# One vector product joined to the step before it, and softmax tail marks moved, in a transformer block on eight cores

### What is the reference?

```python
# x: 16 x 2048 x 1024
x = x + attn(layernorm(x))      # 16 heads of 64, softmax, projection
x = x + ffn(layernorm(x))

# ffn, hidden width 4096; q(v) = round(v * 256) / 256
h = q(x @ w1 + b1)
y = interp(h, 33 points of exact GELU on [-4, 4])   # 0 below -4, h above 4
h = q(y)
out = q(h @ w2 + b2)
```

### What was edited?

The second vector product of `act_E6b` moves into the vector step of `act_E56`, behind a drain, and signals once for both. `act_E78` and the reuse of buffers wait for that signal. `act_E6b` and its history go. In attention the four marks of the normalisation move two key tiles earlier.

```diff
@@ -669,7 +669,7 @@
                     emit_st(0, pr == 0)
                     emit_st(1, pr == 0)
                     emit_pv(0)
-                    tmarks = {8: 0, 10: 1, 12: 2, 14: 3}
+                    tmarks = {6: 0, 8: 1, 10: 2, 12: 3}
                     for kt in range(2, NKT):
                         emit_st(kt, False)
                         if kt in tmarks and pending2[0] is not None:
@@ -934,7 +934,6 @@
         e1_hist = {}
         e5_hist = {}
         e6_hist = {}
-        e6b_hist = {}
         e8_hist = {}
 
         def act_E012(h):
@@ -992,10 +991,8 @@
             i = h % 3
             i4 = h % 4
 
-            def ev(sc, i=i, i4=i4, w=e1_hist[(h, "va")], vd=e6b_hist.get(h - 3)):
+            def ev(sc, i=i, i4=i4, w=e1_hist[(h, "va")]):
                 sc.wait_ge(c_v.sem, w)
-                if vd is not None:
-                    sc.wait_ge(c_v.sem, vd)
                 sc.activation(fu5[:, i, :], ft[:, i4, :], AF.Identity,
                               bias=p155[:, 0:1], scale=1.0 / 64.0).then_inc(c_s.sem, 1)
             p.on("scalar", ev)
@@ -1037,30 +1034,20 @@
                 v.tensor_sub(ft[:, i4, :], fji[:, j, :], fgl[:, j, :])
                 v.drain()
                 v.scalar_tensor_tensor(fki[:, i4, :], ft[:, i4, :], 256.0, fu5[:, i, :],
-                                       ALU.mult, ALU.mult).then_inc(c_v.sem, 1)
-            p.on("vector", ev)
-            c_v.n += 1
-            e6_hist[h] = c_v.n
-
-        def act_E6b(h):
-            i = h % 3
-            i4 = h % 4
-            j = h % 2
-
-            def ev(v, i=i, i4=i4, j=j, w=e6_hist[h]):
-                v.wait_ge(c_v.sem, w)
+                                       ALU.mult, ALU.mult)
+                v.drain()
                 v.scalar_tensor_tensor(fu5[:, i, :], fgl[:, j, :], 256.0, fki[:, i4, :],
                                        ALU.mult, ALU.add).then_inc(c_v.sem, 1)
             p.on("vector", ev)
             c_v.n += 1
-            e6b_hist[h] = c_v.n
+            e6_hist[h] = c_v.n
 
         def act_E78(h):
             bi, hm = divmod(h, 32)
             i = h % 3
             j = h % 2
 
-            def ev(sc, bi=bi, hm=hm, i=i, j=j, w=e6b_hist[h],
+            def ev(sc, bi=bi, hm=hm, i=i, j=j, w=e6_hist[h],
                    gg=w2_last_of.get(bi - 2)):
                 sc.wait_ge(c_v.sem, w)
                 if gg is not None:
@@ -1189,7 +1176,6 @@
             if g >= 2 and g - 2 < NG:
                 act_E56(g - 2)
             if g >= 3 and g - 3 < NG:
-                act_E6b(g - 3)
                 act_E78(g - 3)
                 if (g - 3) % NHM == NHM - 1:
                     g_done_of[(g - 3) // NHM] = c_s.n
```

### What does the profiler show before the change?

One profiled execution on the slowest core, in us unless ns is written; L12 is line 12 of the kernel. 1 busy time (PEld: TensorE's weight loads), 2 busy tenths in 40 slices (PEclk: granted clock), 3 DMA queues, 4 the chain that ended last, 5 costly groups with the idle time before them and its releaser, 6 DMA issues.

```text
span 4488.1 us, 41383 instructions; the slowest of 8 cores (4446.8 to 4488.1 us)
## 1 busy us (share of the span) xinstructions
PE 2790.4 (62%) x10880; PEld 961.2 (21%) x10880; DVE 1978.9 (44%) x2865; ACT 2530.5 (56%) x3102; POOL 659.5 (15%) x1234
## 2 busy tenths in 40 slices
PE   0994666777698777667534555555555556465565
PEld 0331111221143111111111122221212222122222
DVE  2024434343403434344334556455565545556563
ACT  1315757657434756758336566565665656656562
POOL 1000000000010000000122222222222222222230
PEclk9887989889799989989755587786867867687788
DMA  8212010100220010110272233233333333333331
GB/s 180 48 26 89 18 63 18 40 22 22 58 31 10 4 40 9 34 32 12 60 112 47 31 63 61 43 61 50 62 54 50 52 52 57 54 59 58 44 65 34
DMA packets 206881, 215.93 MB, mean 48 GB/s; under 512 B 24000, under 2 KB 167360, under 8 KB 206656
## 3 DMA queue, kind: packets, MB, share of 16 engines
q0 software_dynamic: 169792, 95.82, 17.0%
q1 hardware_dynamic: 36864, 117.46, 8.0%
HBM read 265.90 MB, written 33.55 MB: 67 GB/s over the span
## 4 chain that ended last, share of the span: by engine, by line
ACT 30%; PE 27%; DVE 13%; issue 11%; ACTq 7%; DMA 6%; DVEq 5%; POOL 1%; SPq 0%; POOLq 0%
ACT PTb L646 10%; ACTq L1024 6%; PE pA L442 6%; PE pAT L660 5%; DMA xstream<-x 5%; PE pA L633 4%; ACT fji L1068 4%; DVE ft L1037 4%; ACT fu L1025 4%; PE pBT L662 3%; ACT fgl L1026 3%; ACT fji L1028 3%; DVE fu L1052 3%; PE pA L479 3%; PE pA L1102 3%
## 5 line engine op out<-in xcount | busy, mean ns | idle before, releaser
L646 ACT ACTIVATE PTb<-pA,negB 128x1024 bf16<-128x1024 f32 x1024 | 1103.9, 1112 | 462.4 <-PE pA L636 441.3
L957 PE MATMUL pA<-xn,w1s 128*128 128x512 bf16 x2048 | 734.3, 525 | 834.5 <-ACT ft L971 816.1
L819 POOL DMA_DIRECT2D w1s<-w x1024 | 548.8, 579 | 1579.1 <-PE pA L957 1553.7
L660 PE MATMUL pAT<-PTb,vtm 128*65 128x512 bf16 x1024 | 410.2, 401 | 265.8 <-ACT PTb L646 191.4
L1102 PE MATMUL pA<-w2b,gbuf 128*128 128x512 bf16 x2048 | 481.4, 396 | 151.1 <-ACT gbuf L1070 151.1
L1068 ACT ACTIVATE fji<-fu,cmc 128x512 f32<-128x512 f32 x256 | 184.7, 721 | 590.8 <-DVE fu L1052 590.8
L957 PEld LDWEIGHTS pA<-xn,w1s 128*128 128x128 bf16 x2048 | 237.2, 122 | 1295.9 <-issue 1208.8
L633 PE MATMUL pA<-qfm,kfm 64*128 64x512 bf16 x1024 | 404.8, 405 | 48.3 <-DVEq L734 47.0
L662 PE MATMUL pBT<-PTb,vtm 128*65 128x512 bf16 x1024 | 408.5, 399 | 0.0
L636 PE MATMUL pA<-qfm,kfm 64*128 64x512 bf16 x1024 | 405.0, 405 | 0.0
L982 DVE TENSOR_SCALAR fki<-ft 128x512 f32<-128x512 f32 x256 | 112.0, 438 | 600.3 <-ACT ft L971 600.3
(11 more groups left out here) (79 smaller groups left out, 3105.8 us busy)
## 6 DMA issues: line engine op xcount, KB each, us to landing
w1s<-w POOLq DMA_DIRECT2D x1024, 64.0 KB, 2.4
xstream<-x SPq DMA_DIRECT2D x96, 512.0 KB, 4.0
x1rd<-x1s SPq DMA_DIRECT2D x64, 512.0 KB, 4.8
x1s<-x1t SPq DMA_DIRECT2D x32, 512.0 KB, 2.9
out<-outt SPq DMA_DIRECT2D x64, 256.0 KB, 2.1
wstr<-wqkv POOLq DMA_DIRECT2D x96, 128.0 KB, 5.1
w2b<-w POOLq DMA_DIRECT2D x32, 256.0 KB, 26.1
attn<-stgB POOLq DMA_DIRECT2D x64, 64.0 KB, 1.9
```

The lines of the kernel that those rows point to most:

```text
L646: sc.activation(PT[:, kt % 2, :], pA[:, off:off + 1024], AF.Exp, bias=negB[:, 0:1], scale=SCALE).then_inc(c_s.sem, 1)
L660: t.matmul(pAT[0:65, :], lhs[:, 2 * pr, :], PT[:, kt % 2, 0:512], start=(kt == 0), stop=(kt == NKT - 1), skip_group_check=True)
L819: gp.dma_start(out=w1s[:, sl, dc, :], in_=w1[dc * 128:(dc + 1) * 128, grp * 256:(grp + 1) * 256]).then_inc(c_lw[sl].sem, 16)
L957: ins = t.matmul(pA[:, hb * 512:(hb + 1) * 512], w1s[:, sl, dc, (hm % 2) * 128:(hm % 2 + 1) * 128], xn2[:, bi % 2, dc, :], start=(dc == 0) ...
```

### How long did it take before?

| | us |
|---|---|
| measured time, median of 3 (lowest, highest) | 4463.04 (4461.77, 4540.68) |
| the profiled execution: its time, its span | 4489.66, 4488.1 |
| busy PE, DVE, ACT, POOL | 2790.4, 1978.9, 2530.5, 659.5 |
| the idle time of ACT before L1068, 256 times | 590.8 |
| one hidden tile on DVE: L982, L985, L1007, L1009, L1037, L1039, L1052 | 0.44, 0.43, 0.45, 0.69, 0.69, 0.69, 0.68 |
| one output eviction on DVE: L1126, L1131, L1133 | 0.68, 0.44, 0.69 |
| one hidden tile on ACT: L971, L999, L1025, L1026, L1028, L1068, L1070 | 0.67, 0.71, 0.72, 0.71, 0.71, 0.72, 0.72 |

### Faster or slower?

The kernel now needs 12.4% less time.

The changed kernel takes 0.8765 of the time of the kernel before, 95% interval 0.8751 to 0.878: 3912 us, if the 4463 us of before are multiplied by the ratio (the lowest of its executions is 3908.32 us, and the profiled one has a span of 3906.8 us). The prediction was 3945 us, range 3885 to 4050.

A forecast was written before the change was run, and what follows sets the result against it. ScalarE was taken to set the feed-forward pace, with TensorE not the limit. From 4463 us the prediction took off 594 and added back 75, attention counting 0: 3944 us, stated as 3945 us, range 3885 to 4050.

The forecast's parts named there:

- The main cause: Feed-forward: ScalarE's L1068 waits for VectorE's L1052, queued behind the next tile's L1037; 2.32 us per tile, turn 7.03 to 4.71 us.
- The strongest way to the other side: Feed-forward: TensorE stays at its lower level, 24 against 21.1 us, no gain, about 4460 us; chance of within 2% 0.03.
- 11 us per block: Feed-forward: ScalarE's wait for TensorE, 66.8 us in the window, about 11 us per block, stays after the change.
- The ceiling: Feed-forward: the most the change could save, 2.32 us on each of 256 tiles, 594 us.
- What came back: Feed-forward: VectorE in turns with output eviction (4.9 us) and TensorE's bursts return 8 to 10 us per block, about 75 us.
- The marks of attention: Attention: the earlier marks gain nothing, since the first broadcast still comes after the first reciprocal; counted as 0.

### Why was the prediction right, and where its parts were not?

**The main cause, as predicted: ScalarE stood still behind another tile's vector work.** ScalarE sets the pace of the feed-forward stage. Its rounding step for tile g-3 needed a vector product that was issued behind the vector step of tile g-2, which itself had to wait for a Gelu that ScalarE runs just ahead of the rounding. That cost 2.31 us in each turn of 7.03 us, 590.8 us of idle time in all. Issued one turn earlier, the product is there 2.2 us ahead of need, the idle time is 4.1 us, the turn 4.62 us. With the wait alone put back into the changed kernel, all else as changed, it took 1.0073 times the time of the kernel before, and the idle time was there again (628.3 us). With only the order changed, and the product still separate and in the turn of its reader, the kernel took 4005 us at its lowest.

**The strongest way to the other side did not happen.** The prediction's worst case held TensorE at its lower level, three tiles and a burst of 32 matmuls then needing 24 us against 21.1 us for three turns before. The granted clock of the stage rose instead, from 0.74 to 0.82 on core 6 (2240 us to the end), while TensorE's wait for the eviction fell from 814.7 to 424.3 us; that the shorter idle times raised the clock was not tested apart. These are the windows of core 6 around the same time of the stage, first before, then after (columns: window, its length, busy us of PE, PEld, DVE, ACT and POOL with their instructions, PEclk, DMA share, GB/s):

```profile
3000.00:3060.00 60.00, 24.26 (x55) 7.19 (x56) 34.47 (x63) 39.68 (x61) 16.26 (x31) 0.54 0.37 58
```

```profile
3010.00:3060.00 50.00, 32.62 (x113) 11.86 (x113) 45.70 (x84) 47.39 (x74) 22.33 (x42) 0.81 0.64 99
```

The two windows do not hold the same mix of groups and bursts, so their 0.54 and 0.81 overstate the rise; over all cores and the whole span it went from 0.815 to 0.861. It is not the cause of the gain: ScalarE waited for TensorE 105.8 us in the stage before and 100.9 us after, nearly all at the start of the stage and at the starts of blocks, and that difference of 5 us is all that a faster TensorE gave there. The step at which a block starts, where a burst waits for the last tile of the block before, still takes 15.5 us against 18.5 us, an excess over an ordinary turn of 10.9 and 11.5 us. That these 11 us per block stay, as predicted, was right.

**The ceiling was too low.** I had taken the wait alone off each turn, 256 x 2.32 = 594 us. A turn shrank by 2.41 us, not by 2.32, which makes 617 us; the idle time was not all. The rounding step, when it no longer waits, also starts before its predecessor has ended: L1025 starts at 3000.59 and lasts 0.71 us, and L1055 starts 0.62 us after it. The Trainium skill has this on the page ScalarE: Activation LUTs, section What ACT_TABLE_LOAD costs: back-to-back activations overlap by about 93 ns; the trace agrees, 0.71 less 0.62 is 0.09 us. The three turns at the end without a new tile are part of the 256: there 83 us become 76.5 us on most cores.

**What came back was sized right for the wrong reason.** I took off 75 us and put them to VectorE, which I gave 4.9 us per turn where outputs are evicted, and to TensorE's bursts. 617 us less the measured 551 us are 66 us given back. So the forecast gain of 519 us was 32 us short, 23 of them in the ceiling and 9 in what comes back; that the size of the second is so near is luck. For with the LayerNorm tiles of the stage left out, the change was worth 603 us, and turns with an eviction cost only 0.3 to 0.4 us more than others, about 14 us in all (617 less 603). Two things were off. VectorE needs 4.07 us per tile when it runs without a gap (L1006 at 3036.59 and 3040.66 in the changed kernel), not 4.2 with the drain: the drains are paid for by the overlap of its instructions where none stands between them. With 1.9 us of eviction per three turns that is 4.7 us, just above ScalarE's 4.62 (on 4.2 us it would have been 4.8, not 4.9). And ScalarE reads results of the turn before, so that VectorE may fall behind for a turn without stopping it.

The larger part, some 52 us, is a term that I did not have. A LayerNorm tile puts a square root on ScalarE that waits for statistics made in the same turn, so it feels every lag of VectorE. On core 6, the two tiles in question, first the kernel before:

```profile
2929.23 0.67 ACT L971 ACTIVATE ft<-pA,b 128x512 f32<-128x512 f32 x1
...
2930.07 0.43 DVE L982 TENSOR_SCALAR fki<-ft 128x512 f32<-128x512 f32 x1 [0.54 <-ACT ft L971]
...
2930.92 0.69 DVE L862 BATCH_NORM_STATS2 ln2d<-x1rd 128x6 f32<-128x512 f32 x1
...
2932.83 1.28 ACT L876 ACT_TABLE_LOAD   x1 [2.93 <-DVE ln2d L867]
```

and the changed kernel:

```profile
2917.91 0.67 ACT L970 ACTIVATE ft<-pA,b 128x512 f32<-128x512 f32 x1
2918.02 0.69 DVE L1006 SCALAR_TENSOR_TENSOR ft<-fki,fu 128x512 f32<-128x512 f32 x1
2918.63 0.68 DVE L1034 TENSOR_TENSOR ft<-fji,fgl 128x512 f32<-128x512 f32 x1
...
2920.76 0.42 DVE L981 TENSOR_SCALAR fki<-ft 128x512 f32<-128x512 f32 x1
...
2921.60 0.69 DVE L862 BATCH_NORM_STATS2 ln2d<-x1rd 128x6 f32<-128x512 f32 x1
...
2923.51 1.28 ACT L876 ACT_TABLE_LOAD   x1 [4.94 <-DVE ln2d L867]
```

Before, ScalarE's stall had also let VectorE finish: it was waiting for the eviction of L971, and clipped and took statistics at once. Now, when the eviction ends, VectorE still has the difference and the two products of an older tile (L1034, L1036, L1039) before it and comes to the clip 2.85 us after the eviction began, not 0.84. The square root waits 4.94 us instead of 2.93. Over the stage ScalarE waits 130.2 us for these statistics, where the kernel before has

```profile
ACT L876 <- DVE ln2d L867: 83.6, 28, 3.3
```

47 us, and with the neighbouring wait for the scale (46.5 us before, 57.6 us after) 58 us come back here, in line with the 52 us by which the gain grew when the tiles were left out.

Two more kernels bear this out. With the wait alone put back into the changed kernel, VectorE's instructions in the same order as changed, ScalarE stands still again and its wait for the statistics is 83.9 us, as before: it is the stall that had let VectorE finish. And with the order alone changed, the product not joined, the wait is 92.5 us, and the turns of the LayerNorm tiles take 41 us less than in the changed kernel. So the join pays in the other turns and costs in these.

**The marks of attention, counted as zero, are zero within the noise.** With them alone the kernel took 1.0002 times its time (0.9958 to 1.0046). Each broadcast still comes after the reciprocal that it reads. The first one now runs before the second reciprocal has ended (core 4 of the changed kernel: reciprocals end at 850.36 and 853.58 us, the broadcast starts at 852.58), and that cost nothing that the runs show.

### What carries over to other kernels?

In a software pipeline on engines that run in issue order, look at each consumer's wait and ask what stands between the producer and its own inputs: a product that was ready to run, but issued behind another tile's step, cost a third of the turn here. Move it a whole turn ahead of its reader, not just in front of the obstacle (4.62 against 5.05 us per turn). When the stall goes, price the steps that have a round trip within one turn, since the stalled engine had given its partners time to catch up: those steps, not the busiest engine's total, took most of the give-back (52 of 66 us).

### What did the runs show of the hardware that was not expected?

- An explicit drain between two 128x512 vector products cost 0.15 us: start to start 0.76 us with it (dependent products), 0.61 us without (independent ones). Where VectorE was on the path (the wait put back), the turn grew by 0.17 us.
- The swap of activation tables back from the square root took 1.28 us and no more: L1023's table load ran from 2926.43 to 2927.71 and its Gelu began at 2927.72. The Trainium skill, page ScalarE: Activation LUTs, section What ACT_TABLE_LOAD costs, gives the same 1283 ns but adds a drain of about 1380 ns, 2.66 us per switch; here the instruction before the load had just ended and none of that drain is seen, so the measurement decides. The load ahead of the square root, 1.28 us too, comes at the end of a wait, which could hide a drain.
- The last burst of 256 matmuls, the same work after the same 31 us of idle, took 56.88 us on core 2 and 68.44 us on core 7 of one execution of the kernel before. On both cores the first matmuls started 0.427 us apart, at the lower level of 1.2 GHz. The others started 0.216 us apart on core 2, at the upper level of 2.4 GHz (granted clock 1.00 from 4396 to 4450 us), and nearly all of them 0.263 us apart on core 7, at a steady 0.81: the spacing of neither level, but one between them. Core 6 comes to the same 0.263 us within its last burst, and cores 4 and 5 show 0.81 from 140 to 325 us, with TensorE busy throughout, where the six others have 0.92 or 0.93. In the changed kernel all eight cores needed 76.5 us from the last eviction to the end. No run here says why.

What stays open: that the LayerNorm give-back comes from VectorE's older work ahead of the statistics is read from the waits of four kernels and from leaving the tiles out; issuing the statistics ahead of the clip, or the product ahead of its reader without the join in the LayerNorm turns alone, was not tried.
